# Linear attention in chunks of 128 tokens with a carried state, in place of running sums per value column

### What does this kernel compute?

```python
q = jax.nn.elu(x @ Wq + bq) + 1.0;  k = jax.nn.elu(x @ Wk + bk) + 1.0;  v = x @ Wv + bv
def step(carry, qkv):                       # over the tokens i
    s, z = carry                            # s: 8x8 per head, z: 8 per head
    q_i, k_i, v_i = qkv
    s = s + jnp.einsum('bhd,bhm->bhdm', k_i, v_i)
    z = z + k_i
    qs = jnp.einsum('bhd,bhdm->bhm', q_i, s)
    qz = jnp.einsum('bhd,bhd->bh', q_i, z)[..., None]
    return ((s, z), qs / (qz + 1e-06))
x = _layernorm(x + values @ Wo + bo)
```

### What does the change do?

Each batch is cut into eight chunks of 128 tokens. Inside a chunk, scores of keys against queries are formed for all 16 heads, four heads to a PSUM bank: `keep_apart` lays q out in four copies, each zero outside one of four heads of a group of 32 rows, so that one matmul on 32 rows gives the scores of four heads side by side. The scores are masked causally, three banks by VectorE straight out of PSUM, the fourth copied out by ScalarE and masked by GpSimd, and multiplied with the values, which `lay_values` lays out with zeros around each head. What earlier chunks contribute comes from a 128x128 state, advanced once per chunk and kept block-diagonal with the mask `same`. The scan remains only for the denominators, once per batch. The value projection is done once in token rows, the keys are transposed in addition (`turn_k`), pieces share one bank after the front, and values and projections of a batch go by halves. The inputs `later`, `same`, `place_of` and `spread_of` (128x8x128, for turning the denominators) replace `sel` and `spread`, and Wv is loaded as 128x128 and no longer as 128x8x128. The waits and buffers of the remaining pieces follow.

```diff
...
+        FRONT = [("turn_x", 0), ("turn_x", 1), ("q", 0), ("k", 0), ("q", 1), ("k", 1), ("v", 0), ("turn_k", 0)]
+        def pieces_at(b, c, late):
+            ahead = b + 1 if b + 1 < B else None
+            at = {
+                (0, 0): [("v", b, 1)], (0, 1): [("turn_k", b, 1)],
+                (1, 0): [("project", b - 1, 1)] if b else [], (1, 1): [("turn_x", ahead, 0)],
+                (2, 0): [("den", b, 0)], (2, 1): [("turn_x", ahead, 1)],
+                (3, 0): [("q", ahead, 0)], (3, 1): [("turn_share", b, 0)],
+                (4, 0): [("k", ahead, 0)], (4, 1): [("q", ahead, 1)],
+                (5, 0): [("k", ahead, 1)], (5, 1): [("spread", b, 0)],
+                (6, 0): [("v", ahead, 0)], (6, 1): [("spread", b, 1)],
+                (7, 0): [("turn_k", ahead, 0)], (7, 1): [("project", b, 0)],
+            }[c, late]
...
+            def lay_values(b, half):
+                m = 2 * b + half
+                pool.wait_ge(*reads(index["v", b, half]))
+                if m >= 2:
+                    pool.wait_ge(num_ps, NH2 * (m - 1))
+                else:
+                    pool.wait_ge(zeroed, 1)
+                for s in range(GH):
+                    nc.gpsimd.tensor_copy(v_apart[:, half, :, s, :].rearrange("p t (g c) -> p t g c", g=NG)[:, :, :, s * HD:(s + 1) * HD],
+                                          v[:, half, :, :].rearrange("p t (g c) -> p t g c", g=NG)[:, :, :, s * HD:(s + 1) * HD]).then_inc(v_laid, 1)
+            def mask_last(n):
+                pool.wait_ge(taken, n + 1)
+                apart_of = lambda a: a.rearrange("p (s n) -> p s n", s=GH)
+                own = apart_of(weights[:, n % 2, MASKED, :])
+                nc.gpsimd.tensor_tensor(own, own, later[:, :].unsqueeze(1).broadcast_to([P, GH, P]), ALU.mult).then_inc(masked_last, 1)
...
+            nc.gpsimd.memset(v_apart[:, :, :, :, :], 0.0).then_inc(zeroed, 1)
+            lay_values(0, 0)
+            pool.wait_ge(mask_in, 16 * 5)
+            mask_last(0)
             for b in range(B):
-                for j in range(NJ):
-                    scaled_scan(b, j)
-                    if j == 3:
+                for c in range(NT):
+                    n = b * NT + c
+                    if n + 1 < CHUNKS:
+                        mask_last(n + 1)
+                    if c == 0:
+                        scaled_scan(b)
+                    if c == 1:
+                        lay_values(b, 1)
...
+            def keep_apart(b, half):
+                m = 2 * b + half
+                act.wait_ge(qk_rdy, 4 * b + 2 * half + 1)
+                if m == 0:
+                    act.wait_ge(mask_in, 16 * 5)
+                if m >= 2:
+                    act.wait_ge(score_ps, NG * NH2 * (m - 1))
+                for s in range(GH):
+                    nc.scalar.activation(apart[:, half, :, s, :], q[:, b % 2, half * HALF:(half + 1) * HALF].rearrange("p (t n) -> p t n", t=NH2),
+                                         ACT.Copy, scale=place_of[:, s:s + 1]).then_inc(apart_rdy, 1)
+            def take_scores(n):
+                if n >= 2:
+                    act.wait_ge(num_ps, n - 1)
+                act.wait_ge(score_ps, NG * (n + 1))
+                nc.scalar.copy(weights[:, n % 2, MASKED, :], ps[:, MASKED, :]).then_inc(taken, 1)
...
+            def scores(n):
+                b, c = n // NT, n % NT
+                half = c // NH2
+                if c % NH2 == 0:
+                    pe.wait_ge(apart_rdy, GH * (2 * b + half + 1))
+                    pe.wait_ge(qk_rdy, 4 * b + 2 * half + 2)
+                for g in range(NG):
+                    if n and g < MASKED:
+                        pe.wait_ge(masked, MASKED * (n - 1) + g + 1)
+                    elif n:
+                        pe.wait_ge(taken, n)
+                    else:
+                        pe.wait_ge(*reads(len(FRONT) - NG + g))
+                    rows = slice(GH * HD * g, GH * HD * (g + 1))
+                    nc.tensor.matmul(ps[:, g, :], k[rows, b % 2, c * P:(c + 1) * P], apart[rows, half, c % NH2, :, :].rearrange("p s n -> p (s n)"), start=True, stop=True).then_inc(score_ps, 1)
+            def carried(n):
+                b, c = n // NT, n % NT
+                half, cols = c // NH2, slice(c % NH2 * P, (c % NH2 + 1) * P)
+                if c % NH2 == 0 and n >= NT:
+                    pe.wait_ge(vals_rdy, n // NH2 - 1)
+                if c:
+                    pe.wait_ge(state_rdy, (NT - 1) * b + c)
+                    nc.tensor.matmul(num_b[half][:, cols], state[:, (c - 1) % 2, :], q[:, b % 2, c * P:(c + 1) * P], start=True, stop=False)
+                if c < NT - 1:
+                    if c == 0:
+                        pe.wait_ge(state_rdy, (NT - 1) * b)
+                    if c % NH2 == 0:
+                        pe.wait_ge(*reads(index["turn_k", b, half]))
+                        pe.wait_ge(*reads(index["v", b, half]))
+                    last = nc.tensor.matmul(state_b, kt[:, half, c % NH2, :], v[:, half, c % NH2, :], start=True, stop=(c == 0))
+                    if c:
+                        last = nc.tensor.matmul(state_b, ident[:, :], state[:, (c - 1) % 2, :], start=False, stop=True)
+                    last.then_inc(state_ps, 1)
+            def products(n):
+                b, c = n // NT, n % NT
+                half, cols = c // NH2, slice(c % NH2 * P, (c % NH2 + 1) * P)
+                if c % NH2 == 0:
+                    pe.wait_ge(v_laid, GH * (2 * b + half + 1))
+                pe.wait_ge(masked, MASKED * (n + 1))
+                pe.wait_ge(masked_last, n + 1)
+                for s in range(GH):
+                    for g in range(NG):
+                        rows = slice(GH * HD * g, GH * HD * (g + 1))
+                        last = nc.tensor.matmul(num_b[half][rows, cols], v_apart[:, half, c % NH2, s, rows], weights[:, n % 2, g, s * P:(s + 1) * P],
+                                                start=(c == 0 and s == 0), stop=(s == GH - 1))
+                last.then_inc(num_ps, 1)
...
+                for c in range(NT):
+                    n = b * NT + c
+                    if n + 1 < CHUNKS:
+                        scores(n + 1)
+                    carried(n)
+                    for late in range(2):
+                        if late:
+                            products(n)
+                        for kind, of, half in pieces_at(b, c, late):
+                            piece(index[kind, of, half], kind, of, half)
...
-            def key_value(b, m):
-                g = b * HD + m
-                if m == 0:
-                    dve.wait_ge(q_rdy, 2 * b + 2)
-                if g >= 3:
-                    read = g - 3
-                    dve.wait_ge(scan_rdy, NJ * (read // HD) + read % HD + 2)
-                for s in range(2):
-                    n, cols = 2 * g + s, slice(s * HALF, (s + 1) * HALF)
-                    dve.wait_ge(v_ps, n + 1)
-                    nc.vector.scalar_tensor_tensor(kv[:, g % 3, cols], v_b[n % 3], bv[:, m:m + 1], k[:, b % 2, cols], ALU.add, ALU.mult).then_inc(kv_rdy, 1)
...
+            def mask_scores(n):
+                if n >= 2:
+                    dve.wait_ge(num_ps, n - 1)
+                for g in range(MASKED):
+                    dve.wait_ge(score_ps, NG * n + g + 1)
+                    apart_of = lambda a: a.rearrange("p (s n) -> p s n", s=GH)
+                    nc.vector.tensor_tensor(apart_of(weights[:, n % 2, g, :]), apart_of(ps[:, g, :]), later[:, :].unsqueeze(1).broadcast_to([P, GH, P]), ALU.mult).then_inc(masked, 1)
+            def keep_state(n):
+                b, c = n // NT, n % NT
+                dve.wait_ge(state_ps, (NT - 1) * b + c + 1)
+                nc.vector.tensor_tensor(state[:, c % 2, :], state_b, same[:, :], ALU.mult).then_inc(state_rdy, 1)
...
+                for c in range(NT):
+                    n = b * NT + c
+                    if n + 1 < CHUNKS:
+                        mask_scores(n + 1)
+                    if c < NT - 1:
+                        keep_state(n)
+                    if c == 0:
+                        if b:
+                            add_residual(b - 1, 0)
+                            values(b - 1, 1)
...
```

More of the change, by code:

```diff
@@ L328, in linear_into @@
         xs = sb("xs", [P, B * NT, D])
[L329 to L333, removed]
+        wq, wk, wv, wo = (sb(n, [P, D]) for n in ("wq", "wk", "wv", "wo"))
+        bq, bk = sb("bq", [P, 1]), sb("bk", [P, 1])
+        bv_all, bo_all = sb("bv_all", [P, D]), sb("bo_all", [P, D])
+        heads, spread_of, one = sb("heads", [P, H]), sb("spread_of", [P, NT, D]), sb("one", [P, 1])
+        later, same, place_of = sb("later", [P, P]), sb("same", [P, P]), sb("place_of", [P, GH])
         xT = sb("xT", [P, 2, T])
         q, k = sb("q", [P, 2, T]), sb("k", [P, 2, T])
-        kv, scan, qscan = sb("kv", [P, 3, T]), sb("scan", [P, 3, T]), sb("qscan", [P, 3, T])
+        apart = sb("apart", [P, 2, NH2, GH, P])
+        weights = sb("weights", [P, 2, NG, HALF])
```

(134 more changed lines are left out.)

146 lines of the change are left out of this document (81 added, 65 removed).

### What did one profiled run look like?

One profiled execution on the slowest core, in us unless ns is written; L12 is line 12 of the kernel. 1 busy time (PEld: TensorE's weight loads), 2 busy tenths in 40 slices (PEclk: granted clock), 3 DMA queues, 4 the chain that ended last, 5 costly groups with the idle time before them and its releaser, 6 DMA issues. The chain is left out here.

```text
span 1876.6 us, 26422 instructions
## 1 busy us (share of the span) xinstructions
PE 1695.8 (90%) x9454; PEld 867.2 (46%) x9454; DVE 1186.0 (63%) x1900; ACT 1216.8 (65%) x2359; POOL 892.4 (48%) x542
## 2 busy tenths in 40 slices
PE   7888569999999999999999999779999999898975
PEld 3434256555565555655555555324333333332354
DVE  6887987997779887698877667531414223120296
ACT  2122104766767476766677576668999999999833
POOL 3555305788776678756787677850000000000033
PEclk9999789999999999999999999979999999999988
DMA  3000032212112111211121110130221312201001
GB/s 86 0 11 1 1 117 81 86 44 86 54 44 60 39 54 44 65 40 54 38 65 54 44 54 23 57 124 23 68 91 42 116 45 69 83 31 37 1 12 36
DMA packets 38379, 97.65 MB, mean 52 GB/s; under 512 B 5008, under 2 KB 15968, under 8 KB 38112
## 3 DMA queue, kind: packets, MB, share of 16 engines
q1 hardware_dynamic: 38240, 95.86, 16.4%
HBM read 50.23 MB, written 28.84 MB: 42 GB/s over the span
## 5 line engine op out<-in xcount | busy, mean ns | idle before, releaser
L936 POOL TENSOR_TENSOR b_psum<-b_psum,b_probs 128x1024 f32<-128x1024 f32 x192 | 462.8, 2410 | 221.3 <-ACT b_probs L1078 215.0
L2369 ACT ACTIVATE c_probs<-banks 128x1024 f32<-128x1024 f32 x512 | 483.6, 1029 | 38.5 <-PE banks L2418 23.0
L1078 ACT ACTIVATE b_probs<-banks 128x1024 f32<-128x1024 f32 x256 | 255.4, 1020 | 230.0 <-PE banks L1218 229.3
L1183 PE MATMUL banks<-b_w,b_xh 128*128 128x480 f32 x1024 | 355.1, 399 | 34.2 <-issue 14.2
L1428 DVE TENSOR_TENSOR b_gated<-banks,b_g 128x480 f32<-128x480 f32 x512 | 310.2, 652 | 111.8 <-PE banks L1183 101.4
L1444 DVE TENSOR_REDUCE b_tok<-b_gated 128x192 f32<-128x960 f32 x256 | 281.3, 1137 | 0.5
L1047 ACT ACTIVATE b_share<-b_o,b_picked 128x64 f32<-128x64 f32 x1080 | 269.0, 340 | 1.7 <-DVE b_o L1469 1.7
L2432 PE MATMUL banks<-c_probs,c_vg 128*32 128x512 f32 x2048 | 251.0, 608 | 3.0 <-DVEq L2483 2.7
L1253 PE MATMUL banks<-b_probs,b_tok 128*64 128x512 f32 x1024 | 251.1, 611 | 2.6 <-ACT b_probs L1078 2.6
L1183 PEld LDWEIGHTS banks<-b_w,b_xh 128*128 128x128 f32 x1024 | 194.9, 190 | 117.8 <-issue 59.8
L1218 PE MATMUL banks<-b_qq,b_kk 64*128 64x512 f32 x1536 | 231.3, 424 | 5.4 <-DVE b_gated L1428 4.6
(11 more groups left out here) (248 smaller groups left out, 1807.6 us busy)
## 6 DMA issues: line engine op xcount, KB each, us to landing
b_w<-b_split_w SPq DMA_DIRECT2D x24, 960.0 KB, 4.7
b_kk<-b_kk SPq DMA_DIRECT2D x64, 256.0 KB, 3.6
c_heads<-c_split SPq DMA_DIRECT2D x24, 512.0 KB
c_keys<-c_heads SPq DMA_DIRECT2D x16, 512.0 KB, 3.7
c_queries<-c_heads SPq DMA_DIRECT2D x16, 512.0 KB, 4.7
b_split_w<-b_w SPq DMA_DIRECT2D x8, 960.0 KB, 6.1
b_raw_w<-in_L_ffn_W SPq DMA_DIRECT2D x8, 480.0 KB, 4.1
c_heads<-c_split SPq DMA_DIRECT2D x8, 384.0 KB
```

Of the source, the lines that this page charges most:

```text
L936: nc.gpsimd.tensor_tensor(psum[:, par, :], prev, probs[:, i % 4, :], ALU.add).then_inc(psum_rdy, 1)
L1078: nc.scalar.activation(probs[:, i % 4, :], score_b[i % 2], ACT.Exp).then_inc(exp_rdy, 1)
L1183: last = nc.tensor.matmul(proj_b[u % WAYS][:, 0:HALF_W], a[:, x_of % 2, t * P:(t + 1) * P], w[:, par, part, j, :], start=(i == 0), stop=(i ...
L2369: nc.scalar.activation(probs[:, step % 4, c, :, :], unit_b[u % NU], ACT.Exp, scale=float(HD) ** -0.5).then_inc(exp_rdy, 1)
```

### What were the times without the change?

| | before |
|---|---|
| time, median of 3 runs | 1872.82 us (1871.97 to 1877.06) |
| profiled execution | 1878.52 us, span 1876.6 us |
| busy over the span | PE 1695.8 (90%), DVE 1186.0 (63%), ACT 1216.8 (65%), POOL 892.4 (48%) |
| GpSimd multiply of scan and q (L448) | 88.2 us busy, 2452 ns each, x36; waited 93.4 us for the scan |
| PE busy in 14 to 60, 60 to 105, 105 to 150 us | 39.36, 38.68, 37.32 us |
| DVE busy in the same | 38.58, 36.48, 35.08 us |
| POOL busy in the same | 25.20, 24.49, 26.79 us |
| granted TensorE clock in the same | 0.96, 0.92, 0.92 |

### What was predicted before the run?

The prediction took TensorE to bound the linear attention at 42 us a batch instead of 50; 4 x 8 us saved plus about 1, from 1872.8, gave 1838 us, with a range of 1808 to 1864.

### Faster or slower?

The kernel needs nearly the same time, 0.36% less.

The kernel became slightly faster: 1869.33 us (median of 8, 1860.72 to 1870.16) against 1873.28 us for the kernel before (median of 8, 1870.2 to 1878.25). The ratio is 0.9964, with a 95% interval of 0.9949 to 0.9979, or some 7 us; the forecast was 35. In the two profiled executions the span went from 1876.6 to 1865.9 us, and the first stage is all of it but 1.5 us: the expert stage starts at 227.37 us instead of 236.52. The pair shows more than the medians, which are 4.0 us apart: the execution profiled before, at 1878.52 us, was slower than any of the eight. The stage's 9 us are therefore good to a few us only.

The account below looks back on a forecast made before the run.

Parts of the forecast that it names:

- I take 42, waits included: Linear attention stage: each of four batches takes 42 us, from a range of 37 to 48, instead of 50.
- the tail: After the last values product: about 3 us shorter, since half the values are done earlier.
- sixteen column-tiled products of a chunk: TensorE, per chunk: at best 0.061 us each, 0.12 us by extrapolation, so 1.0 to 1.9 us.
- The carried state's matmuls: TensorE, per chunk: three matmuls for the carried state take about 0.75 us.
- the projections and transposes: TensorE, per batch: some 16 us, given as an estimate.
- The way to a slower kernel: Short column-tiled matmuls do not overlap, 0.25 us each; batch 55 us, kernel about 1893 us; slower had chance 0.09.
- The 4 x 8 + 1 = 33 us saved: Whole kernel: 8 us saved in each of four batches, plus about 1, from 1872.8, hence near 1838 us.
- Products at 4 us a chunk: Slower case on TensorE: column-tiled products at 0.25 us each cost 4 us a chunk, making a batch 55 us.
- VectorE's products and scans: Kernel before: two 0.73 us products and a 2.28 us scan per value column, about 38 of a batch's 50 us.
- TensorE becomes the limit: Linear attention after the change: TensorE bounds at 37 to 48 us a batch; VectorE 33, ScalarE and GpSimd about 25 each.
- The loop started: Start of the batches: some 2 us later, since scores wait for eight front pieces and the spread query.

### Why was the prediction wrong?

**The main cause.** The forecast was 1838 us, from 42 us for each of four batches instead of 50, waits included. Measured were 1869.33 us. From the running sum of one batch to that of the next the first batch took 41.2 us and the next two 47.9 and 47.2; the last, up to its last values product, took 51.4. The failing step is "I take 42, waits included": it priced TensorE's work and a few waits of ordinary chunks, and none of the stops that TensorE's program order makes at a turn from one batch to the next, nor the half clock after them. With five pieces of other engines' work moved in the changed kernel, and none added or dropped, it took 1837.15 us, and its first stage ended 30.9 us earlier. In the loop over the batches 21.1 us less of it was idle time of TensorE, and the same matmuls were busy 9.2 us less, at a higher granted clock (1.00 in the last three batches, before the moves 0.84 to 0.96). That this is nearly the 1838 us forecast for the change itself is partly chance: the batches then took about 40 us and not 42, the tail did not get shorter as forecast, and the kernel before measured 1876.74 us beside it and not 1872.8.

**The prices of the work: right.** The terms of the sum were good. I had forecast 1.0 to 1.9 us for the sixteen column-tiled products of a chunk, at most 1.4 us for its scores and 0.69 us for a mask. At full clock they took 1.08, 1.14 and 0.68 us. The carried state's matmuls, put at 0.75 us, took 0.77 (36.18 to 36.95 us in the trace of the changed kernel), and the projections and transposes, put at 16 us a batch without a row to show it, come to 15.4. TensorE's busy time was 39.3 us a batch, and 37.0 with the stops gone. The way to a slower kernel, that short column-tiled matmuls would not overlap and cost 4 us a chunk, did not come true.

**How the terms were added: not right.** The batch was summed to 37 to 48 us, but eight chunks of 1.4, 1.0 to 1.9 and 0.75 us and the 16 us give 41 to 48. So the 42 us chosen stood at the low end of the work alone, with some 1 us left for waits. Three slips mattered less. The 4 x 8 + 1 = 33 us saved lead from 1872.8 to 1840 us, not 1838. Products at 4 us a chunk would make a batch of 65 us by the same terms, not 55. In the kernel before, VectorE's products and scans take 32 us of a batch's 50, not 38 (127.2 us in all).

**"TensorE becomes the limit": half right.** Its order of work sets the pace, since VectorE waited 57.8 us for scores. The amount of its work is not what the whole stage waits for: with half of the products left out of the kernel with the five moves, 14 us of TensorE's work, the stage ended only 1.5 us sooner, and its lead was 2.2 us where the clock dropped in that single execution, near the end of the last batch. Projections and transposes share one PSUM bank, where there were two before. In the chunks read in the traces its round trip, fill, evict and fill again, is what the next scores stand behind, and the products fit beside it. Whether shorter scores or projections, which are part of that round trip, or a second bank would shorten a chunk is open.

**Which stops.** VectorE copied the next batch's values out after three other jobs, and added the residual after the masks: moving these two alone brought the start of the next stage forward by 15.9 us (1850.1 us for the kernel). ScalarE's key copy stood behind the norm of the batch before: with that norm and half of the layout of q moved later as well it was 22.2 us (1843.13 us). GpSimd cleared a buffer of the next layer's gates behind fourteen small instructions, which stopped VectorE for 9.0 and TensorE for 8.2 us: clearing it earlier alone brought 7.4 us (1857.23 us, 12.1 us less by the medians). The first batch has no predecessor whose norm or residual could interfere, only the stop of 2.9 us near its end, and so it met its 42 us with 41.2; with the five moves it took 39.1.

**The masks.** That three masks a chunk are too many for VectorE is not borne out: TensorE stood for masks once in the loop, behind the clearing of the gate buffer. With one mask cut to a quarter in the changed kernel, some 13 us less work, the stage ended 7.8 us sooner in one execution, 6.4 us of it in the second batch, where two stops shrank by 1.5 and 0.4 us and the clock did not drop; the third batch took 47.2 us either way.

**The ends.** The loop started 1.2 us later, where some 2 us were forecast. The tail was forecast 3 us shorter and took 19.8 us, before 19.6: the last output projection stood 4.19 us for VectorE's residual in the one piece bank, behind the gate steps.

### What carries over to other kernels?

When a change moves the bound to an engine that works in program order, busy time per step is only a floor: walk through its instructions at the irregular places (turn of a batch, last batch) and ask for each what must be evicted first, and what that engine has queued ahead of the eviction. Put the eviction that a queue of matmuls stands behind first in its engine's order; here five such moves were worth 31 us of the stage, where the rewrite without them had brought 9. A stop can cost more than its length, if the clock falls behind it, so compare the duration of identical matmuls before and after a stop.

### What was not expected of the hardware?

Some stops are paid twice. At 103.4 us of the changed kernel, after 2.92 us without work, eight matmul records took 2.07 us instead of 1.16 and the next eight 1.68 instead of 1.14, the 1.2 GHz level for most of them. The length of the stop alone does not decide it: the same stop of 2.92 us one turn earlier and one turn later, ending at 57.0 and 152.1 us, was followed by records at full clock, 1.16 us, and after the earlier one the drop came only behind the next stop, of 2.48 us. Nor does the code: with the gate buffer cleared earlier, which changes nothing at that place, the first of these stops was followed by 2.08 us.

VectorE and GpSimd slowed each other on data in SBUF. The scan over 1024 tokens, whose vector of ones the change moved from PSUM to SBUF, took 2.40 to 3.22 us in the changed kernel; before, it had never taken more than 2.28. The k step of 128x512 from two SBUF operands took 0.69 us alone and 1.75 us beside GpSimd's mask, and GpSimd's copies of 0.29 us took up to 2.30 us beside the scan. The Trainium skill, in "SBUF — State Buffer", section "SBUF: two separate sides", says that the two engines share a port pair: of a VectorE instruction with two SBUF inputs and a GpSimd instruction that reads SBUF, the one that starts first has the pair until it ends, and the other blocks. By that rule the ones in PSUM had kept the scan out of it, and the trace agrees: the masks and residual additions, with one operand in PSUM, kept to 0.69 us or less throughout. The delays fall in the turns. The k step stood ahead of the value copy, so about 1.06 us (1.75 less 0.69) of each stop of 2.92 us is this delay by the rows; what the delays cost alone was not measured.
